# Output projection as three products of split parts in the rounded type, with the up weights' load moved

### Which function is being tuned?

```python
def attention(x, attn_bias, mask, g_in, null_attn_bias, null_kv, Wq, Wkv, Wo, g_out):
    xn = layernorm(x, g_in)
    q = (xn @ Wq).reshape(b, n, H, DH).transpose(0, 2, 1, 3) * scale
    k, v = split(xn @ Wkv)              # each with the null row in front
    sim = einsum('bhid,bjd->bhij', q, k) + bias
    attn = softmax(where(mask, where(causal, neg, sim), neg))
    out = einsum('bhij,bjd->bhid', attn, v)
    out = out.transpose(0, 2, 1, 3).reshape(b, n, INNER)
    return layernorm(out @ Wo, g_out)

x = x + attention_0(x)
x = x + attention_1(x)      # q and k normalised, bias from a small network
x = x + experts(x)          # w_gate, w_up, w_down and a shared pair
x = x + attention_3(x)
```

### What does the change do?

The output projection becomes three passes of eight float32r matmuls: high part of the tile by high part of Wo, high by low, low by high. ScalarE writes the high part of a tile as it leaves PSUM (oT_high), and VectorE a second time reads the same bank and subtracts the high part (take_low). oT_high and oT_low have one buffer each. Wo lands in a buffer of its own for layer 0 and in wo_landing for layers 1 and 3, and is rounded by ScalarE (round_out) and subtracted by GpSimd and VectorE (out_low), once for each layer. To find room, the up weights of the experts no longer have a landing buffer: they land where the query and gate weights do, once the gate weights are split; the query weights of layer 3 then wait for the split of the up weights. The down weights land in wo_landing.

```diff
-            w = dict(wo=sb(f"wo_{which}", [P, NP, D])[:, :, :], bias=sb(f"bias_{which}", [P, 2, NP, S])[:, :, :, :])
+            w = dict(bias=sb(f"bias_{which}", [P, 2, NP, S])[:, :, :, :])
...
+        wo_landing = sb("wo_landing", [P, NP, D])[:, :, :]
+        wo_parts = split("wo", [P, NP, D])
...
-        qT = sb("qT", [P, 2, NP, PW])
+        qT_odd = sb("qT_odd", [P, NP, PW])
...
+        with nc.sbuf_tensor("wo_first", [P, NP, D], F32) as wo_first:
+            pass
...
+            qT = [attention("qT_even", [P, NP, PW]), qT_odd]
             pr = attention("pr", [P, NP, 2, S])
             prT = attention("prT", [P, NP, P])
-            oT = attention("oT", [P, 2, NP, P])
-            w_up = attention("w_up", [P, KC, E, M])
+            oT = [attention_only.enter_context(nc.sbuf_tensor(f"oT_{part}", [P, NP, P], F32R)) for part in ("high", "low")]
...
-        w_gate = wq_landing[:, :, :].rearrange("p k (e m) -> p k e m", e=E)
-        w_down = early_w["wo"]
+        w_gate = w_up = wq_landing[:, :, :].rearrange("p k (e m) -> p k e m", e=E)
+        w_down = wo_landing
+        wo_raw = {"L0": wo_first[:, :, :], "L1": wo_landing, "L3": wo_landing}
...
-            for k in range(KC):
-                sp.dma_start(w_up[:, k], a["L2_cond_w_up"][:, k * P:(k + 1) * P, :].rearrange("e p m -> p e m")
-                             ).then_inc(w_up_landed, 16)
...
-            sp.wait_ge(y_done, NT)
+            for half in range(2):
+                sp.wait_ge(wo_split[half], 2)
             sp.dma_start(w_down, a["L2_cond_w_down"].rearrange("e m n -> m e n")).then_inc(w_down_landed, 16)
 
 
             sp.wait_ge(gate_split, KC)
+            for k in range(KC):
+                sp.dma_start(w_up[:, k], a["L2_cond_w_up"][:, k * P:(k + 1) * P, :].rearrange("e p m -> p e m")
+                             ).then_inc(w_up_landed, 16)
+            sp.wait_ge(up_split, KC)
             load_q_weights("L3")
             sp.wait_ge(x_done, MOE_TILES)
             load_kv_weights("L3")
             load_bias("L3")
+            sp.wait_ge(down_split, 2)
...
             def out_projection(s):
-                w = W[layer(s)]
-                if s % NT == 0:
-                    pe.wait_ge(w_rest_landed[layer(s)], REST_LOADS)
+                n_layer, first = s // NT, s % NT == 0
                 if s == 0:
                     pe.wait_ge(logits_ready, 1)
-                pe.wait_ge(oT_ready, 2 * s + 2)
+                if first:
+                    pe.wait_ge(wo_high, 2 * n_layer + 2)
+                pe.wait_ge(oT_high, 2 * s + 2)
                 if s == LAST:
                     pe.wait_ge(item_free[0], in_bank_before(len(ALL_ITEMS), 0))
                 elif s:
                     pe.wait_ge(y_taken, s)
-                for n in range(NP):
-                    last = nc.tensor.matmul(y_bank(s), oT[:, s % 2, n, :], w["wo"][:, n, :], start=(n == 0), stop=(n == NP - 1))
+                for part, (outs, weights) in enumerate(((oT[0], wo_parts[0]), (oT[0], wo_parts[1]), (oT[1], wo_parts[0]))):
+                    if part == 2:
+                        pe.wait_ge(oT_ready, 2 * s + 2)
+                    for n in range(NP):
+                        if part == 1 and first and n % (NP // 2) == 0:
+                            pe.wait_ge(wo_split[n // (NP // 2)], n_layer + 1)
+                        last = nc.tensor.matmul(y_bank(s), outs[:, n, :], weights[:, n, :],
+                                                start=(part == n == 0), stop=(part == 2 and n == NP - 1))
                 last.then_inc(y_done, 1)
...
+            def round_out(name, half):
+                n, chunks = LAYERS.index(name), slice(half * NP // 2, (half + 1) * NP // 2)
+                sa.wait_ge(w_rest_landed[name], REST_LOADS)
+                if n:
+                    sa.wait_ge(y_done, n * NT)
+                nc.scalar.activation(wo_parts[0][:, chunks], wo_raw[name][:, chunks], ACT.Copy).then_inc(wo_high, 1)
...
-                    if s >= 2 and b == 0:
-                        sa.wait_ge(y_done, s - 1)
+                    if s and b == 0:
+                        sa.wait_ge(y_done, s)
                     sa.wait_ge(pv_done, 2 * s + b + 1)
-                    nc.scalar.activation(oT[:, s % 2, :, b * S:(b + 1) * S], pv_ps[:, b, :].rearrange("p (c i) -> p c i", c=NP),
-                                         ACT.Identity, bias=W[layer(s)]["nv_col"]).then_inc(oT_ready, 1)
+                    nc.scalar.activation(oT[0][:, :, b * S:(b + 1) * S], pv_ps[:, b, :].rearrange("p (c i) -> p c i", c=NP),
+                                         ACT.Identity, bias=W[layer(s)]["nv_col"]).then_inc(oT_high, 1)
...
+                if s in (1, NT + 1):
+                    for half in range(2):
+                        round_out(LAYERS[s // NT], half)
...
+                        if g == NG - 1 and c in (2, 3):
+                            round_out("L3", c - 2)
...
+            def out_low(name, half):
+                n, chunks = LAYERS.index(name), slice(half * NP // 2, (half + 1) * NP // 2)
+                pool.wait_ge(wo_high, 2 * n + half + 1)
+                tt(wo_parts[1][:, chunks], wo_raw[name][:, chunks], wo_parts[0][:, chunks].bitcast(F32), ALU.subtract
+                   ).then_inc(wo_split[half], 1)
...
+                if s == 1:
+                    for half in range(2):
+                        out_low("L0", half)
+                if s == NT + 1:
+                    out_low("L1", 0)
...
             null_logits("L3")
+            for half in range(2):
+                out_low("L3", half)
...
+            def take_low(s):
+                for b in range(SEQ):
+                    tokens = slice(b * S, (b + 1) * S)
+                    if s % NT == 0 and b == 0:
+                        ve.wait_ge(w_rest_landed[layer(s)], REST_LOADS)
+                    if s and b == 0:
+                        ve.wait_ge(y_done, s)
+                    ve.wait_ge(oT_high, 2 * s + b + 1)
+                    stt(oT[1][:, :, tokens], pv_ps[:, b, :].rearrange("p (c i) -> p c i", c=NP), W[layer(s)]["nv_col"],
+                        oT[0][:, :, tokens].bitcast(F32), ALU.add, ALU.subtract).then_inc(oT_ready, 1)
 
             def y_stats(y):
 
                 nc.vector.reciprocal(rc[:, k], den[:, k]).then_inc(rc_ready, 1)
 
             def step(s):
+                if due(s - 2, s):
+                    take_low(s - 2)
                 for k in range(2):
                     score_max(s, k)
                 items(s, "xT")
...
+                if s == NT + 1:
+                    out_low("L1", 1)
...
             def experts():
+                take_low(MOE_TILES - 2)
                 route_logits(0)
                 rank_experts(0)
                 y_stats(MOE_TILES - 2)
                 route(0)
+                take_low(MOE_TILES - 1)
...
             for s in (LAST - 1, LAST):
+                take_low(s)
                 y_stats(s)
```

More of the change, by code:

```diff
@@ L312, in program @@
         shared_weights = ((s_gate_parts, s_gate), (s_up_parts, s_up), (s_down_parts, s_down))
-        act = [qT[:, 1, 2 * n:2 * n + 2, :].rearrange("p c n -> p (c n)") for n in range(2)]
-        hid = [qT[:, 1, 4 + 2 * n:6 + 2 * n, :].rearrange("p c n -> p (c n)") for n in range(2)]
+        act = [qT_odd[:, 2 * n:2 * n + 2, :].rearrange("p c n -> p (c n)") for n in range(2)]
+        hid = [qT_odd[:, 4 + 2 * n:6 + 2 * n, :].rearrange("p c n -> p (c n)") for n in range(2)]
         logitsT = sq[:, 0, :]
-        tmp = late_w["wo"].rearrange("p c n -> p (c n)")
+        tmp = wo_landing.rearrange("p c n -> p (c n)")
         h_pos = tmp[:, 0:D]
@@ L447, in program @@
         pv_done = sem("pv_done")
+        oT_high = sem("oT_high")
         oT_ready = sem("oT_ready")
+        wo_high = sem("wo_high")
+        wo_split = [sem(f"wo_split_{half}") for half in range(2)]
         y_done = sem("y_done")
@@ L522, in load_rest @@
                 sp.dma_start(w["gout"], rows(a[s["gout"]], P, 0, 0, [[1, D]])).then_inc(n, 16)
-                sp.dma_start(w["wo"], a[s["wo"]].rearrange("(c p) n -> p c n", p=P)).then_inc(n, 16)
+                sp.dma_start(wo_raw[name], a[s["wo"]].rearrange("(c p) n -> p c n", p=P)).then_inc(n, 16)
             load_x(0)
@@ L754, in scores @@
                             keys = kU[row, m % 2, at:at + S] if r or cosine(s) else kvT[row, m % 2, t * SEQ + b, 0, :]
-                            last = nc.tensor.matmul(sc_ps[b * S:(b + 1) * S, k, n, :], qT[row, m % 2, n, at:at + S],
+                            last = nc.tensor.matmul(sc_ps[b * S:(b + 1) * S, k, n, :], qT[m % 2][row, n, at:at + S],
                                                     keys, start=False, stop=(n == NP - 1),
@@ L1054, in item @@
                         sa.wait_ge(scores_done, 2 * m - 2)
-                    dst = qT[:, m % 2, 2 * n:2 * n + 2, :].rearrange("p c n -> p (c n)")
+                    dst = qT[m % 2][:, 2 * n:2 * n + 2, :].rearrange("p c n -> p (c n)")
```

(7 more changed lines are left out.)

### What does the profiler show before the change?

How to read it: one execution, slowest core, us unless ns; L and a number is a source line. 1 busy time by engine, 2 the same in 40 slices (tenths; PEclk the granted TensorE clock), 3 DMA queues, 4 the chain that set the end, 5 groups by cost and what they waited for, 6 DMA issues and landing times.

```text
span 458.8 us, 9955 instructions; the slowest of 8 cores (439.3 to 458.8 us)
## 1 busy us (share of the span) xinstructions
PE 420.6 (92%) x3930; PEld 351.2 (77%) x3930; DVE 271.8 (59%) x609; ACT 211.3 (46%) x371; POOL 185.9 (41%) x273
## 2 busy tenths in 40 slices
PE   5976999999999999998878999999999978999974
PEld 5865888787787887887756768787779967888753
DVE  2568677655557656676777565566646246656730
ACT  3545366543454544445355333332525247555641
POOL 6574544444625414426667212000100044646751
PEclk9999888887787777788889999999999989999998
DMA  7962600280000020011000024000000000000000
GB/s 159 147 162 76 166 1 1 37 207 0 1 1 2 13 83 0 1 36 58 2 1 0 1 59 104 1 1 0 1 0 1 1 3 2 1 14 14 25 24 23
DMA packets 24966, 16.44 MB, mean 36 GB/s; under 512 B 11072, under 2 KB 24152, under 8 KB 24920
## 3 DMA queue, kind: packets, MB, share of 16 engines
q1 hardware_dynamic: 24920, 15.81, 14.3%
HBM read 14.75 MB, written 1.06 MB: 34 GB/s over the span
## 4 chain that ended last, share of the span: by engine, by line
PE 38%; issue 33%; POOL 16%; DVE 7%; SPq 2%; ACT 2%; DMA 1%; POOLq 0%; ACTq 0%; DVEq 0%
PE y_ps L807 10%; PE pt_ps L675 5%; POOL ex L1372 5%; POOL pr L1380 5%; PE pj_ps L675 3%; PE pv_ps L791 3%; PE sc_ps L755 3%; PE pt_ps L775 3%; PE pj_ps L697 2%; PE sc_ps L876 2%; PE pt_ps L876 1%; DVE sc L1689 1%; PE pj_ps L807 1%; SPq L514 1%; POOL xy_rstd L1346 1%
## 5 line engine op out<-in xcount | busy, mean ns | idle before, releaser
L1372 POOL TENSOR_TENSOR ex<-sc,mx 128x520 f32<-128x520 f32 x48 | 50.7, 1056 | 127.0 <-DVE mx L1691 125.5
L807 PE MATMUL y_ps<-wo_late,oT 128*128 128x256 f32 x240 | 56.7, 391 | 1.2 <-ACT oT L1077 1.2
L1380 POOL TENSOR_TENSOR pr<-ex,rc 128x512 f32<-128x512 f32 x48 | 49.7, 1044 | 11.9 <-DVE rc L1699 11.5
L807 PEld LDWEIGHTS y_ps<-wo_late,oT 128*128 128x128 f32 x240 | 46.0, 197 | 7.7 <-ACT oT L1077 1.7
L1087 ACT ACTIVATE ex<-ex 128x520 f32<-128x520 f32 x48 | 30.5, 637 | 40.5 <-POOL ex L1372 40.4
L1696 DVE TENSOR_REDUCE den<-ex 128x8 f32<-128x520 f32 x48 | 32.8, 684 | 12.3 <-ACT ex L1087 12.2
L1095 ACT ACTIVATE prT<-pt_ps 128x512 f32<-128x512 f32 x48 | 26.6, 595 | 20.5 <-PE pt_ps L775 20.4
L755 PEld LDWEIGHTS sc_ps<-kU,qT 64*64 64x64 f32 x1024 | 32.1, 166 | 4.8 <-issue 4.3
L1689 DVE TENSOR_TENSOR sc<-sc_ps,bias_late 128x512 f32<-128x512 f32 x32 | 22.0, 689 | 21.8 <-PE sc_ps L755 21.1
L1691 DVE TENSOR_REDUCE mx<-sc 128x8 f32<-128x520 f32 x48 | 33.4, 695 | 1.6
L807 PE MATMUL y_ps<-wo_early,oT 128*128 128x256 f32 x128 | 34.3, 429 | 0.0
(11 more groups left out here) (364 smaller groups left out, 1051.9 us busy)
## 6 DMA issues: line engine op xcount, KB each, us to landing
wq_landing<-in_L_cond_Wq SPq DMA_DIRECT2D x3, 1024.0 KB, 8.4
X<-in_x SPq DMA_DIRECT2D x4, 256.0 KB, 5.5
wo_early<-in_L_cond_Wo SPq DMA_DIRECT2D x1, 1024.0 KB, 10.1
w_up<-in_L_cond_w_up SPq DMA_DIRECT2D x2, 512.0 KB, 10.9
wo_late<-in_L_cond_Wout SPq DMA_DIRECT2D x1, 1024.0 KB, 8.2
wq_landing<-in_L_cond_w_gate SPq DMA_DIRECT2D x2, 512.0 KB, 10.0
wo_early<-in_L_cond_w_down SPq DMA_DIRECT2D x1, 1024.0 KB, 7.3
wo_late<-in_L_cond_Wo SPq DMA_DIRECT2D x1, 1024.0 KB, 8.6
```

The source lines that it names most:

```text
L807: last = nc.tensor.matmul(y_bank(s), oT[:, s % 2, n, :], w["wo"][:, n, :], start=(n == 0), stop=(n == NP - 1))
L1372: tt(ex[:, k], sc[:, k], mx[:, k].unsqueeze(2).to_broadcast([P, NP, S + 1]), ALU.subtract).then_inc(shifted, 1)
L1380: tt(pr[:, :, k, :], ex[:, k, :, 0:S], rc[:, k].unsqueeze(2).to_broadcast([P, NP, S]), ALU.mult).then_inc(pr_ready, 1)
```

### How long did it take before?

| what | value |
|---|---|
| time, median of 2 runs | 463.35 us (461.08 to 465.63) |
| profiled execution, its own time | 460.49 us |
| its span, core 4 (the slowest) | 458.8 us |
| spans of the eight cores | 439.3 to 458.8 us |
| mean granted TensorE clock of the cores | 0.902 to 0.977 |
| busy: TensorE, VectorE, ScalarE, GpSimd | 420.6, 271.8, 211.3, 185.9 us |
| chain that ended last: TensorE, issue, GpSimd, VectorE | 38, 33, 16, 7% |
| output projection in that chain (y_ps and pj_ps, line 807) | 10% and 1% |

### What happened to the run time?

The edit cost 0.9% of the run time.

The changed kernel takes 468.74 us (median of 17 runs, 467.75 to 471.16); the kernel before took 462.66 us beside it (16 runs, 450.35 to 466.7). The ratio is 1.009, with a 95% interval from 1.0047 to 1.0132: slower by about 1%, where 447 us was forecast. One of the 16 runs of the kernel before took 450.35 us, the others 459 us and more. In two later measurements, on two different chips, the kernel before takes 450.15 and 449.12 us, and the changed one, run again beside the latter, 467.92 us: ratio 1.0425 (1.0358 to 1.0493), slower by 4%.

What follows compares the result with a forecast made beforehand. The prediction took TensorE to set the pace where the change acts: 22 us saved less 8 us of costs is 14 us gained, plus 2 us from the clock, giving 447 us, with 433 to 460 us as the range.

Steps and rivals of the forecast that it cites:

- TensorE sets the pace: Where the change acts: TensorE busy 28.91 of 30 us at clock 0.79, 29.99 of 30 us at full clock.
- its saving of 22 us: TensorE time over all tiles of the attention layers: 16 x 1.05 + 8 x 0.7 = 22 us less.
- VectorE would make the low parts in its free time for 4 us: Two VectorE operations per tile, ahead of the score additions: 0.3 to 0.7 us late, paid in last steps and layer starts.
- The saving of 1.14 us per tile in the slower stretch: Output projection, 120 to 150 us: sixteen records of 4.38 us become 24 products of about 3.24 us.
- The strongest rival: Softmax chain waits for both VectorE operations in all 24 steps: 33 us against 22 us, 474 us; over 2% slower: 0.07.
- The clock was expected to give back 2 us: TensorE clock may recover a little with less of the four-byte work: 2 us more gained.
- The 3 us for splitting the weights: Splitting the weights three times, on GpSimd in the first layer's second step: 3 us of cost.
- the moved loads cost nothing: The moved weight loads land long before they are needed; no cost was put on them.
- The 1 us for the single output buffer: Keeping only one output buffer: 1 us of cost.

### Why was the prediction wrong?

The main cause of the measured outcome is the pair of VectorE operations per tile that make the low part of the attention output. Added alone to the kernel before they took it from 450.15 to 469.48 us; left out of the changed kernel they took it from 467.92 or 468.74 us to 445.61 us. The forecast had put about 4 us on them.

The steps of the prediction that failed are two: that TensorE sets the pace wherever its busy share is near 100%, so that its saving of 22 us would be had in full, and that VectorE would make the low parts in its free time for 4 us. In their place the runs showed 4.5 us for the saving less the splitting and the single buffer, and 19 to 23 us for the low parts.

Point by point ("tiles 2 to 6" is the time between the maxima of these tiles on VectorE, in the first layer; tiles 17 to 23 are in the last):

- "TensorE sets the pace" was read from 28.91 busy of 30 us at a clock of 0.79 and 29.99 of 30 us at full clock. In the first layer it does not hold. With the low part left out and the shorter projection kept, tiles 2 to 6 took 48.0 us, as before. With 16 of the 24 products left out as well, the step from tile 3 to 4 still took 12.0 us at full clock, though TensorE was busy 9.59 us in it and not 11.98 us; VectorE was busy 11.6 of these 12.0 us before and after. In this step VectorE has no free time. In the other steps of that layer, before the change, no engine is busy throughout, and the waits in the timelines run from engine to engine; which chain sets their length was not tried. In some steps of the last layer TensorE does set the pace: from tile 20 to 21 it was busy for the whole of 9.38, 8.81 and 7.00 us with the float32 projection, with 24 short products and with 8. The Trainium skill (Perfetto Trace Analysis, "Identifying the Most-Contended Engine") says that the busy share of matmuls is no good measure of how close a kernel is to its limit. In the two steps before the change it is 100%, and TensorE set the length of one and not of the other, so here it did not tell the pace either.
- The saving of 1.14 us per tile in the slower stretch was read at a clock of 0.79; the changed kernel's clock was 0.94 on the same core from 120 to 150 us. At full clock a projection of 24 short products took 2.88 us near the end, against 3.46 us before; 2.76 us was forecast. 24 times the 0.6 us is 14 us, not 22 us. In the sum itself 16 tiles stand at 1.05 us, where half at 1.14 and half at 0.70 us would be 0.92 us. Of the 14 us, the last layer gave 2.0 us (tiles 17 to 23 took 52.9 us and not 54.9 us), and in the first layer tiles 2 to 6 gave nothing. TensorE's busy time fell from 395 and 402 us (the two cores of the kernel before that never stood at 0.81) to 385 to 387 us (three cores), the kernel's time by only 4.5 us, the cost of splitting the weights included.
- The VectorE operations were forecast at 0.69 us each, "in time that VectorE mostly spends waiting for the scores", late by 0.3 to 0.7 us and paid in few steps. They take 0.74 us. In one step VectorE stood idle 3.04 us for ScalarE's high part before them, and GpSimd's subtraction came 3.59 us after the start of ScalarE's copy, not 1.67 us. Tiles 2 to 6 took 54.0 us against 48.0 us; on a core that was at full clock, the step from tile 3 to 4 grew by 1.3 us, nearly the 1.4 us of the two operations. With the pair placed behind the maxima these tiles were back at 48.8 us, but tiles 7 to 15 took 139.3 us instead of 126 to 131 us and the kernel 475.95 us; TensorE waited 36.6 us in all for the low parts. So place alone does not remove the cost.
- The strongest rival named 33 us for the two operations (24 x 1.4 us) against 22 us gained, 474 us. It comes nearest: 19 us lost and 4.5 us gained. But the full 1.4 us was not paid in every step: the last layer lost 0.7 us per step (57.2 us against the 52.9 us without the low part, over six steps), the first 1.5 us (54.0 against 48.0 us, over four steps).
- The clock was expected to give back 2 us. In the first comparison it gave back more, and that hides most of the loss there. In the profiled run of the kernel before, cores 4 to 7 stood at 0.81 of full speed for most of the time from 54 to 216 us, and cores 2 and 3 for most of 149 to 312 us; these six took 457.0 to 458.8 us. Cores 0 and 1 were never at 0.81 and took 439.3 and 447.8 us. Windows of 60 to 90 us, kernel before, core 1 and core 4:

```profile
60.00:90.00 30.00, 27.61 (x305) 23.79 (x304) 25.14 (x52) 18.12 (x33) 17.38 (x23) 1.00 0.14 23
```

```profile
60.00:90.00 30.00, 29.02 (x293) 24.64 (x290) 23.15 (x45) 17.42 (x32) 14.76 (x20) 0.81 0.05 10
```

No core of the changed kernel's profiled run stood at 0.81. The kernel before took 450 and 449 us in the two later measurements, with a mean clock of 0.95 to 0.98 on each core; only one of these 14 runs took 476.27 us, with cores 0 to 3 at 0.85 to 0.87. So the loss is 18.8 us where the two kernels are measured without the reduced clock, and 6.1 us in the first comparison: 12.7 us of it were not seen there. The Trainium skill (TensorE: Matmul & The Clock Gate, "Seeing it yourself") tells of a peak-current limit that takes a whole die to 13/16 of the clock once three of its cores run dense matmuls. The number agrees with the 0.81 here; that the whole die goes there does not, as cores 0 and 1 stayed out of it while 2 and 3, on their die, were in it. What brings a run to the reduced clock is open. Over the 22 recorded runs of the changed kernel every core had a mean clock of 0.918 or more. But with the splitting of the second layer's Wo left out, and the same 24 short products, one run of four took 484.28 us with cores 4 to 7 at 0.83 to 0.85.
- Without the reduced clock, the clock went the other way: a mean of 0.95 to 0.98 on the cores of the kernel before, 0.92 to 0.95 on those of the changed one. The lower level, 0.50, comes in spells: on core 4 from 204 to 214 us, and in the first layer for some 4 us near 84 us, in the step from tile 4 to 5 that took 14.5 us instead of 12.0 us. With the pair behind the maxima, tiles 2 to 6 had no such spell. So some of what the low part costs may be paid in clock; how much was not separated.
- The 3 us for splitting the weights held as a small term: without the second layer's split, one of three, the two shortest of four runs took 465.3 and 465.6 us, 2.3 to 3.4 us less. That the moved loads cost nothing held too: from tile 15 to 16, the stretch with the expert layer, it is 124.6 us in the changed kernel and 124.4 us before. The 1 us for the single output buffer was not measured by itself.

### What carries over to other kernels?

An engine that is busy nearly all the time need not set the pace: leave some of its work out and see which steps shorten, look in the same step at how busy the others are, and read the cost of a row at the clock that the new kernel will have. When a split into high and low parts moves work from TensorE to VectorE, the question is not whether VectorE has free time on average, but what stands behind the new operations in its queue, and what they wait for. Measure again, on another chip too, where some cores show a reduced clock.

### What did the runs show of the hardware?

A VectorE operation of 0.19 us took 2.26 us while GpSimd subtracted 128x1024 elements with two SBUF operands. Timeline of the changed kernel, core 4:

```profile
157.56 0.19 DVE L1673 TENSOR_TENSOR root_a<-root_b 128x32 f32<-128x32 f32 x1
...
158.03 2.42 POOL L1433 TENSOR_TENSOR wo_low<-wo_landing,wo_high 128x1024 fp32r<-128x1024 f32 x1 [1.66 <-ACT wo_high L1026]
...
158.24 2.26 DVE L1673 TENSOR_TENSOR root_a<-root_b 128x32 f32<-128x32 f32 x1
...
163.15 1.22 DVE L1637 TENSOR_TENSOR wo_low<-wo_landing,wo_high 128x1024 fp32r<-128x1024 f32 x1
...
163.32 1.12 POOL L1423 TENSOR_SCALAR ksm<-kss 128x2 f32<-128x2 f32 x1 [2.87 <-DVE kss L1701]
```

The held operation ends at 160.50 us, 0.05 us after GpSimd's at 160.45 us. It goes the other way too: GpSimd's scalar maximum, 0.22 us elsewhere, takes 1.12 us beside VectorE's subtraction. Without this layer's split the same VectorE operation took 0.19 us. The Trainium skill (SBUF — State Buffer, "SBUF: two separate sides") says that a VectorE operation with two SBUF inputs and a GpSimd operation that reads SBUF exclude each other for a whole instruction; the trace agrees.

The granted clock falls to 0.50, which is 1.2 GHz, in pieces of the stretches in which TensorE has more idle time. With the low part left out and one pass instead of three, the mean clock between tiles 7 and 15 was 0.78 and not 0.91, and that stretch took 126 us and not 117 us, with about the same busy time of TensorE (97.5 and 98.9 us). Work left out of TensorE can so go with a longer stretch. A second reduced level, 0.81, was held for up to 160 us on six of eight cores in one run of the kernel before, while the other two never stood at it.
